# Step-size products moved to GpSimd, and the attention query loop of a two-layer tower spread over four engines

### Which function is being tuned?

```
# Mamba, for each block: 512 channels, 16 states
dBu = (delta * u)[..., None] * Bm[:, :, None, :]      # "du" is delta * u
h   = dA_t * h + dBu_t ;  y_t = einsum(h, C_t)        # a scan over 512 positions

# attention, x: [T=8, 512, 256], 16 heads of 16
score[t, s] = sum over a head of (q[t] + r_w) * (k[s] + p[t - s]) + gap
w = softmax over s ;  out[t] = x[t] + W_o (sum over s of w[t, s] * v[s]) + b
```

### What does the change do?

**Products of step size and input.** `input_scale` goes from DVE's list to POOL's, at the same steps: in step 8 and in step 18 it stands ahead of `input_part(k + 1)` and `output_part(k)`; the first one stands ahead of `input_part(0, 0)`.

**Query loop.** All periods are written out, there is no hardware loop any more.
- The 16 pairs go chunk by chunk (all keys of chunk 0, then of chunk 1). ACT copies the query's chunk into PSUM bank 6 (`load_query`), and `multiply` reads it there.
- POOL makes the seven additions of a query (`add_part`); `mixing` on DVE is left with the product. DVE waits for POOL before it writes a `part` buffer again.
- The weights are split into three bfloat16 parts that add up to them: ACT casts (`hi`), POOL subtracts (`rest1`), ACT casts (`mid`), POOL subtracts (`rest2`), ACT casts (`lo`). In POOL's list `rest1` stands behind addition 3 and `rest2` behind addition 4; in ACT's list `mid` and `lo` stand ahead of `take_weights(3)`.
- `turn_back` is done for two keys at a time (group j): four bfloat16 matmuls give 96 rows (3 parts x 2 keys x 16 heads), ACT copies them out as bfloat16 (`take_weights`), and `weigh` is one bfloat16 matmul for each chunk over these 96 rows; the matmul adds the three parts. Group 0 is turned at the end of the period before.
- `put_out` and `add_out` go through one bank, half by half.

```diff
+            def input_scale(r, half):                      # on POOL; the same lines go from DVE
+                pair = slice(2 * half, 2 * half + 2)
+                pool.wait_ge(prep_vector.sem, prep_vector.at(r, f"delta{2 * half + 1}"))
+                if r:
+                    pool.wait_ge(input_pool.sem, input_pool.at(r - 1, f"dBu{NS * half + NS - 1}"))
+                nc.gpsimd.tensor_tensor(du[:, pair, :], delta[...], u[...], ALU.mult).then_inc(du_pool.sem, 1)
...
+            input_scale(0, 0)
             input_part(0, 0)
             for r in range(B):
                 for k in range(KSTEP):
+                    if k == 8:
+                        input_scale(r, 1)
+                    if k == NS + 2 and r + 1 < B:
+                        input_scale(r + 1, 0)
...
+            def split_rest(t, n):                          # POOL
+                pool.wait_ge(soft_scalar.sem, soft_scalar.at(t, ("hi", "mid")[n]))
+                G.tensor_tensor(left, whole, taken[:, :, n], ALU.subtract).then_inc(soft_pool.sem, 1)
+            def add_part(t, s):
+                pool.wait_ge(mix_vector.sem, mix_vector.at(t, f"m{s}"))
...
+                G.tensor_tensor(mix[:] if s == T - 1 else mix_sum[:], part[:, 0] if s == 1 else mix_sum[:], part[:, s % 3], ALU.add)
+            def queries(softened, mixed):
+                for s in range(1, T):
+                    if mixed is not None:
+                        add_part(mixed, s)
+                    if softened is not None and s in (3, 4):
+                        split_rest(softened, s - 3)
...
+            def turn_back(t, j):                           # PE
+                if j:
+                    pe.wait_ge(row_scalar.sem, row_scalar.at(t, f"w{j - 1}"))
+                    if j == 1 and t + 1 < T:
+                        pe.wait_ge(soft_vector.sem, soft_vector.at(t + 1, "sub"))
+                else:
+                    pe.wait_ge(soft_scalar.sem, soft_scalar.at(t, "lo"))
...
             def weigh(t, s):
-                if s == 0:
-                    pe.wait_ge(soft_scalar.sem, soft_scalar.at(t, "w"))
+                if s % TWO == 0:
+                    pe.wait_ge(row_scalar.sem, row_scalar.at(t, f"w{s // TWO}"))
...
-                    last = mm(ps[:, 2 + 2 * (s % 2) + c, :], unheads[:, s * HC + c, :], w_row[:], True, True)
+                    last = mm(ps[:, 2 + 2 * (s % 2) + c, :], unheads[:, s % TWO, c, :], w_row[:, s // TWO, :], True, True)
...
+                    if mixed is not None and s in (1, 3, 5):
+                        turn_back(mixed, 1 + s // 2)
+                    if softened is not None and s == T - 1:
+                        turn_back(softened, 0)
+                    if mixed is not None and later(mixed) and s in (3, 5):
+                        put_out(mixed - 1, s // 5)
...
+            def queries(scored, softened, mixed, more):    # ACT; "is not None" tests left out
+                exponent(softened)
+                take_weights(mixed, 1)
+                load_query(scored, 1)
+                first_part(softened)
+                take_weights(mixed, 2)
+                other_parts(softened)
+                take_weights(mixed, 3)
+                load_query(scored + 1, 0)
+                scale(scored)
+                take_weights(softened, 0)
...
             def mixing(t, s):                              # DVE
                 dve.wait_ge(mix_tensor.sem, mix_tensor.at(t, f"w{s}"))
+                if s >= 3:
+                    dve.wait_ge(mix_pool.sem, mix_pool.at(t, f"a{s - 2 if s == 3 else s - 3}"))
...
-                    V.tensor_tensor(mix[:] if s == T - 1 else mix_sum[:], part[:, 0] if s == 1 else mix_sum[:], part[:, s % 3],
-                                    ALU.add).then_inc(mix_vector.sem, 1)
```

More of the change, by code:

```diff
@@ L1184, in attention @@
     AHEAD = 8
+    GROUPS = 4
+    PARTS = 3
+    TWO = T // GROUPS
+    ROW = TWO * NH
     def sb(name, shape, dt=F32):
@@ L1255, in _ @@
                 sp.dma_start(dst, src).then_inc(gate_loaded, 16)
+        @block.gpsimd
+        def _(pool):
+            G = nc.gpsimd
+            left = rest[:].rearrange("p n (j r) -> p n j r", j=GROUPS)
+            def split_rest(t, n):
+                whole = s_tok[:].rearrange("p n (j r) -> p n j r", j=GROUPS) if n == 0 else left
+                pool.wait_ge(soft_scalar.sem, soft_scalar.at(t, ("hi", "mid")[n]))
+                taken = split[:, t % 2].rearrange("p n j q r -> p n q j r")
+                G.tensor_tensor(left, whole, taken[:, :, n], ALU.subtract).then_inc(soft_pool.sem, 1)
+            def add_part(t, s):
+                pool.wait_ge(mix_vector.sem, mix_vector.at(t, f"m{s}"))
+                if s > 1:
+                    pool.wait_ge(mix_pool.sem, mix_pool.at(t, f"a{s - 1}"))
+                if s == T - 1 and later(t):
+                    pool.wait_ge(out_tensor.sem, out_tensor.at(t - 1, "out1"))
+                G.tensor_tensor(mix[:] if s == T - 1 else mix_sum[:], part[:, 0] if s == 1 else mix_sum[:], part[:, s % 3],
+                                ALU.add).then_inc(mix_pool.sem, 1)
+            def queries(softened, mixed):
[4 more added lines that the diff above has]
+                        split_rest(softened, s - 3)
+            queries(0, None)
+            queries(1, 0)
+            for t in range(2, T):
+                queries(t, t - 1)
+            queries(None, T - 1)
         @block.tensor
@@ L1375, in _ @@
             queries(2, 1, 0)
-            with pe.Fori(3, T) as t:
+            for t in range(3, T):
                 queries(t, t - 1, t - 2)
@@ L1434, in soften, with exponent @@
+            def exponent(t):
                 act.wait_ge(soft_vector.sem, soft_vector.at(t, "sub"))
                 nc.scalar.activation(s_tok[:], s_tok[:], ACT.Exp).then_inc(soft_scalar.sem, 1)
[L1436 to L1448, removed]
+            left = rest[:].rearrange("p n (j r) -> p n j r", j=GROUPS)
+            def parts(t):
+                return split[:, t % 2].rearrange("p n j q r -> p n q j r")
+            def first_part(t):
+                act.wait_ge(soft_vector.sem, soft_vector.at(t, "w"))
+                nc.scalar.activation(parts(t)[:, :, 0], s_tok[:].rearrange("p n (j r) -> p n j r", j=GROUPS), ACT.Copy).then_inc(soft_scalar.sem, 1)
@@ new lines, in other_parts, with take_weights @@
+            def other_parts(t):
+                act.wait_ge(soft_pool.sem, soft_pool.at(t, "rest1"))
+                nc.scalar.activation(parts(t)[:, :, 1], left, ACT.Copy).then_inc(soft_scalar.sem, 1)
+                act.wait_ge(soft_pool.sem, soft_pool.at(t, "rest2"))
+                nc.scalar.activation(parts(t)[:, :, 2], left, ACT.Copy).then_inc(soft_scalar.sem, 1)
+            def take_weights(t, j):
+                act.wait_ge(back_tensor.sem, back_tensor.at(t, f"back{j}"))
+                if later(t):
+                    act.wait_ge(mix_tensor.sem, mix_tensor.at(t - 1, f"w{TWO * j + TWO - 1}"))
+                nc.scalar.activation(w_row[:, j, :], ps[0:PARTS * ROW, 1, :], ACT.Copy).then_inc(row_scalar.sem, 1)
@@ L1450, in _ @@
+            act.wait_ge(qkv_scalar.sem, qkv_scalar.at(T - 1, f"o{3 * HC - 1}"))
+            load_query(0, 0)
+            queries(0, None, None, True)
+            queries(1, 0, None, True)
+            for t in range(2, T):
+                queries(t, t - 1, t - 2, t + 1 < T)
+            queries(None, T - 1, T - 2, False)
+            queries(None, None, T - 1, False)
         @block.vector
@@ L1541, in queries @@
                         below_peak(softened)
-                    if softened is not None and s == 3:
+                    if softened is not None and s == 2:
                         share(softened)
@@ L1547, in _ @@
             queries(2, 1, 0)
-            with dve.Fori(3, T) as t:
+            for t in range(3, T):
                 queries(t, t - 1, t - 2)
```

156 lines of the change are left out of this document (92 added, 64 removed).

### What does the profiler show before the change?

How to read it: one execution, slowest core, us unless ns; L and a number is a source line. 1 busy time by engine, 2 the same in 40 slices (tenths; PEclk the granted TensorE clock), 3 DMA queues, 4 the chain that set the end, 5 groups by cost and what they waited for, 6 DMA issues and landing times. The chain is left out here.

```text
span 2350.9 us, 16954 instructions
## 1 busy us (share of the span) xinstructions
PE 2082.3 (89%) x5088; PEld 917.5 (39%) x5116; DVE 1693.6 (72%) x2009; ACT 787.4 (33%) x1163; POOL 1238.1 (53%) x546
## 2 busy tenths in 40 slices
PE   8989788988978988988988688989999997989998
PEld 3433343343433433433433233434444443434443
DVE  3576799999999899889889786443499997541000
ACT  2552453454454454444533332124200002202111
POOL 0688888888889889889889984000000004200000
PEclk9999799999999999999989899899999998999999
DMA  6446333333333333333333331010000005494221
GB/s 227 140 136 198 115 99 97 99 101 97 97 98 99 96 98 104 95 97 105 96 95 105 108 101 42 1 45 0 1 0 0 0 0 211 130 346 149 89 96 57
DMA packets 105298, 227.45 MB, mean 97 GB/s; under 512 B 14386, under 2 KB 25450, under 8 KB 99332
## 3 DMA queue, kind: packets, MB, share of 16 engines
q1 hardware_dynamic: 100372, 200.30, 28.6%
q10 hardware_dynamic: 2304, 16.78, 1.7%
q0 software_dynamic: 2544, 9.44, 1.0%
HBM read 201.83 MB, written 24.64 MB: 96 GB/s over the span
## 5 line engine op out<-in xcount | busy, mean ns | idle before, releaser
L383 POOL TENSOR_TENSOR h<-h,c_row 128x1024 f32<-128x1024 f32 x256 | 603.8, 2359 | 146.6 <-DVE h L970 145.3
L377 POOL TENSOR_TENSOR h<-du,b_row 128x1024 f32<-128x1024 f32 x256 | 605.1, 2364 | 79.8 <-DVE du L963 49.1
L970 DVE TENSOR_TENSOR_SCAN h<-ps,h 128x512 f32<-128x512 f32 x512 | 608.5, 1209 | 49.2 <-POOL h L377 44.8
L409 ACT ACTIVATE ps<-delta,a_neg 128x512 f32<-128x512 f32 x512 | 349.1, 689 | 507.8 <-DVE h L970 507.3
L595 PE MATMUL ps<-h,ident 128*128 128x512 f32 x512 | 270.9, 661 | 50.9 <-POOL h L383 49.1
L595 PE MATMUL ps<-mx,up_w 128*128 128x512 f32 x512 | 248.5, 608 | 49.3 <-DVE m_act L999 49.3
L1703 POOL MEMSET base_f<- 128x128 f32 x1 | 0.2, 204 | 520.0 <-POOLq L1240 520.0
L595 PE MATMUL ps<-m_act,down_w 128*128 128x512 f32 x512 | 242.3, 596 | 3.8 <-DVE m_act L1006 2.9
L1722 POOL DMA_DIRECT2D out_dram<-x_in x8 | 5.7, 717 | 327.5 <-DVE x_in L1929 327.5
L595 PEld LDWEIGHTS ps<-h,ident 128*128 128x128 f32 x512 | 101.0, 206 | 181.8 <-issue 107.9
L595 PEld LDWEIGHTS ps<-mx,up_w 128*128 128x128 f32 x512 | 90.5, 189 | 198.8 <-DVE m_act L999 129.6
(11 more groups left out here) (208 smaller groups left out, 2758.9 us busy)
## 6 DMA issues: line engine op xcount, KB each, us to landing
b_row<-bc_dram SPq DMA_DIRECT2D x256, 256.0 KB, 3.2
c_row<-bc_dram SPq DMA_DIRECT2D x256, 256.0 KB, 3.2
tw<-in_tw_dram SPq DMA_DIRECT2D x16, 1024.0 KB, 13.1
own_w<-mixed ACTq DMA_DIRECT2D x16, 1024.0 KB, 8.6
tw<-own_w SPq DMA_DIRECT2D x16, 1024.0 KB, 7.2
x_in<-in_x_dram SPq DMA_DIRECT2D x8, 1024.0 KB, 5.2
mx<-in_x_dram SPq DMA_DIRECT2D x8, 512.0 KB, 4.1
route_region<-in_x_dram SPq DMA_DIRECT2D x8, 512.0 KB, 5.4
```

Source lines behind the costliest of these rows:

```text
L377: nc.gpsimd.tensor_tensor(h[:, k % TILES], du[:, 2 * half:2 * half + 2, :], spread_over(b_row[:, k % 2, :], 2), ALU.mult)\
L383: nc.gpsimd.tensor_tensor(h[:, k % TILES], h[:, k % TILES], spread_over(c_row[:, k % 2, :], 2), ALU.mult)\
L409: A.activation(ps[:, 2 + i, :], delta[:, r % 2, c, :], ACT.Exp, scale=a_neg[:, c, n:n + 1]).then_inc(scan_scalar.sem, 1)
L970: V.tensor_tensor_scan(v, ps[:, 2 + i, :], v, 0.0, ALU.mult, ALU.add).then_inc(scan_vector.sem, 1)
```

### How long did it take before?

| what | value |
|---|---|
| median of 3 timed runs | 2350.65 us (2347.51 to 2354.0) |
| the profiled execution: its own time | 2352.76 us |
| span of the profile (first to last instruction) | 2350.9 us |
| mean granted TensorE clock | 0.954 of 2.4 GHz |
| busy PE, DVE, POOL, ACT | 2082.3, 1693.6, 1238.1, 787.4 us |
| Mamba rounds | 77 to 1441 us |
| last block's experts | 1441 to 1555 us |
| attention: normalisation and projections | 1555 to 1681 us |
| attention: query loop | 1681 to 1963 us |
| feed-forward | 1963 to 2351 us |

### What was expected?

DVE bounds the query loop, PE close behind; in the Mamba rounds DVE and POOL take turns. Mamba -10.7 and loop -32.0 took 2352.8 to 2310.1 us profiled, 2.1 over the median: 2308 us, range 2291 to 2330.

### Faster or slower?

The edit saved 1.5% of the run time.

The changed kernel takes **2313.68 us** (median of three runs, 2309.28 to 2316.98) against 2350.65: a ratio of 0.9846, with a 95% interval of 0.9824 to 0.9868. Forecast were 2308 us, in a range of 2291 to 2330. The profiled execution took 2316.98 us with a span of 2315.2.

A forecast was written before the change was run, and what follows sets the result against it.

The forecast's parts named there:

- The loop's mechanism: Query loop: group 3's weights, copied behind `lo`, stall DVE 2.5 us ahead of key 6's mixing; period 27.3 us.
- The price of the products: Query loop, score products on DVE: reading the query from PSUM changes nothing, 752 ns against 744.
- The loop's sum: Query loop through the last projection: six periods of 27.3 us, then 22.4, 19.8 and 8.3; -32 us.
- PE's clock as a rival: Query loop: PE's clock falls after each idle time of about 2.0 us, +2.6 x 6, 2324 us; chance 0.10.
- Softmax's product as a rival: Query loop: softmax's product on DVE meets a POOL addition, up to +2.4 x 6, 2322 us; chance 0.08.
- Step 18: Mamba rounds 1 to 6, first-half du moved to POOL: 2.55 us in three, 1.37 in three, together 11.8 gained.
- Step 8 worth nothing in the middle rounds: Mamba, second-half du moved to POOL: DVE's gain of 2.76 us ends in its wait for POOL, worth 0.
- Step 8 in the last round: Last Mamba round, second-half du: POOL has no pause, 2.3 us added and about 1.0 of blocking gone, +1.3 us.

The follow-up runs named there:

- the loop alone: The kernel before with only the new query loop; VectorE still makes the products of step size and input: 2320.05 us, ratio 0.9875.
- du in a pause: Changed kernel, 1 added from PSUM, group 3's weights copied ahead of the third part; second-half product ahead of output_part(1) on GpSimd in rounds 1 to 7: 2291.01 us.
- L1044 mended: The changed kernel with ScalarE leaving the routing exponents in PSUM and VectorE adding 1 from there instead of from SBUF: 2306.37 us, ratio 0.9817.

### Why was the prediction right, and where it wasn't?

- *The loop's mechanism*: right. POOL's remainders, ACT's third part ahead of group 3, PE's spreading, DVE's stall: the rows show this chain, and moving one copy in ACT's list removed it. Stall ahead of key 6 1.98 us (2.5 foreseen), all stalls 2.25 (2.8), PE idle 1.66 (2.0), remainders 1.16 us (1.25), additions 2.36 (2.36), period 26.9 (27.3).
- *The price of the products*: right. 739 ns with the query in PSUM against 744 before. By "The TRN2 errata" in VectorE: DVE Perf Modes (the Trainium skill) the estimate was 0.065 us more; the measurement decides, and there is none. The lock in "SBUF: two separate sides" of SBUF — State Buffer (the Trainium skill) agrees with the query from SBUF, where products beside POOL take up to 2.8 us.
- *The loop's sum*: -32 foreseen, -30.3 in the profile. The period after the six was 23.2 instead of 22.4, and the end 30.2 instead of 28.1, as the second projection ran at half clock (3.69 us for four passes). With the loop alone the same four passes took 1.98 and the loop 249.5 us, against 249.6 by the working (1930.7 - 1681.1). That this is so close is luck: up to the first mixing it was 0.4 us shorter than in the working, the six periods 0.9, then the next period 0.9 longer and the end 0.4.
- *PE's clock as a rival*: it did not come in each period; PE idles 1.66 us and goes on at full clock (1.00 in the stretch within the loop). It came in the first period (28.6 us) and at the end.
- *Softmax's product as a rival*: 0.69 us in seven periods, between additions as foreseen. In the one without scores it began 0.94 us into an addition and took 1.96:

```profile
L1627 DVE TENSOR_TENSOR s_tok<-s_tok,total x8: 691/691/1955, 1703.1 to 1881.9; 128x512 f32<-128x512 f32 x8
```

- *Step 18*: right in mechanism and mostly in size. Between the scans of steps 16 and 20, rounds 1 to 5 gain 2.5, 1.3, 2.4, 2.5 and 1.4 us where 2.55 and 1.37 were foreseen; the wait for the tanh that takes a part is there (0.48 in the fourth round, foreseen 0.55). Round 6 lost 1.6 ahead of it, at step 17, where four passes of PE took 3.59 us, and ended at -0.3. That the first seven rounds gained 11.7 us together, with 11.8 in the working, is partly luck: 2.7 of it came in round 1 ahead of step 18, where PE ran longer at half clock in the profile before (3.76 us for four passes, 1.96 after); in the kernel with the loop alone, whose Mamba code is that of before, the round took 172.3 us instead of 174.9.
- *Step 8 worth nothing in the middle rounds*: right in the result, wrong in a reason. I said that POOL is held up by DVE's du there. The row named PE as the releaser, and the kernel with du in a pause shows that it is PE's sums.
- *Step 8 in the last round*: **this is the term that failed**. +1.3 foreseen; du itself cost 1.4 (DVE's lead there falls from 10.2 to 8.8 us), but behind it L1044 met POOL's instructions and DVE lost 6.0, of which 2.2 came back: +3.8 more, where the working had nothing. A step of DVE that I did not touch in the sum became the wait. The working priced the two products and nothing of what stands behind du on DVE.
- *The rest of the Mamba part*: in the last round's head PE starts the projection at half clock (last but one row below: 8.90 us for 16 passes, of which the first four cost 1.8 us too much). Such steps of about 1.7 us come and go from run to run. With the 3.8 us above this makes up the distance of the last round from its forecast: 6.9 instead of 1.3 us longer.

The rows of the new profile behind these points, DVE's wait for the tanh and PE at half clock in round 6, in the last round's head and in the last projection:

```profile
694.70 0.69 DVE L1004 SCALAR_TENSOR_TENSOR m_act<-m_act,ps 128x512 f32<-128x512 f32 x1 [0.48 <-ACT m_act L563]
```

```profile
1183.19 3.59 PE L607 MATMUL ps<-mx,sup_w 128*128 128x512 f32 x4 [2.23 <-DVE m_act L1004]
...
1275.03 8.90 PE L607 MATMUL ps<-zg,w_out 128*128 128x512 f32 x16 [0.64 <-DVE zg L995]
...
1923.67 3.69 PE L1316 MATMUL ps<-mix,x_in 128*128 128x512 f32 x4 [0.84 <-DVE hT L1640]
```

So Mamba gave -5.0 instead of -10.7 us, the loop 1.7 less than foreseen, and what lies between and behind them 0.4 more: 5.7 + 1.7 - 0.4 = 7.0, the distance from 2310.1 to 2316.98 of the profiled execution, within 0.1. With L1044 mended, the Mamba rounds are 9.8 us shorter than before, where the changed kernel's are 4.8.

### What carries over to other kernels?

When work moves to GpSimd, list every VectorE instruction that will now begin beside it, the small ones too, and ask of each whether all its tensors lie in SBUF. In the two kinds tried here, the product of two tensors and the addition of a constant, one operand in PSUM freed it; the reciprocal, all in SBUF, did not wait at all. With two engines close to full, cost both after the change, and then follow the order of the in-order lists, since a copy that stands behind an unrelated wait can set the period. The profile's row names who ended an engine's idle time; read that name before giving the gap a cause.

### What did the runs show of the hardware?

- A VectorE instruction that meets GpSimd does not merely wait for the instruction under way. The 0.16 us of L1044 became 2.38 (one instruction of GpSimd) or 6.97 (three), and du 2.84, 3.19 or 8.01: it can lose again at the boundaries, while GpSimd's list has no pause. The start in the profile does not tell which it will be: with du alone moved, three L1044 that began 12, 13 and 15 ns behind the start of a GpSimd instruction took 0.17, 6.99 and 0.17 us. What decides was not found.
- How long PE had idled does not alone say at which clock it goes on. After 1.66 us in the loop it stayed at 2.4 GHz (granted clock 1.00); after 2.23 us in round 6 four passes ran at 1.2 GHz (0.52). In the last round's head the passes ahead of the projection ran at half clock both before and after the change; the projection, 0.50 and 0.64 us later, began at full clock before (1.00) and at half clock after (0.50). In the last projection the same 0.84 us of idleness was followed by four passes in 3.69 us (0.51) in one kernel and in 1.98 (1.00) in the other. What tips it was not tried.
